# Attention context packed by DMAs and scaled on GpSimd in place of TensorE transposes, with another order at the head

## The chip, the core and the metric

The kernel runs on one core of one Trainium2 chip. The metric is the device time of one execution in microseconds (us). TensorE (PE) multiplies matrices into PSUM, VectorE (DVE) and ScalarE (ACT) read PSUM and SBUF, GpSimd (POOL) reads and writes SBUF only, and DMAs are issued from the queues of SyncE (SP), ACT and POOL. Each engine runs its own instructions in the order in which they are written; semaphores make one wait for another.

## The reference

One layer with gated cross attention and a mixture of experts, on x of shape (4, 512, 256):

```python
q, k, v = heads(layernorm(x) @ Wq.T + bq), heads(ctx @ Wk.T + bk), heads(ctx @ Wv.T + bv)   # 16 heads of 16
attn = softmax(q @ k.T / 4)
x = x + tanh(g_xattn) * (merge(attn @ v) @ Wo.T + bo)
h = layernorm(x)
# the two best of 8 experts per row: silu(h @ fc1[:, :256]) * (h @ fc1[:, 256:]) @ fc2, weighted by softmax
moe = sum_of_two_experts(h)
x = x + tanh(g_ffn) * (moe + silu(h @ gate_w) * (h @ up_w) @ down_w)
```

The change touches `merge(attn @ v)`: the sum over keys of exp(score) times V, divided by the sum of exp(score), laid out so that it can be multiplied by Wo.

## The kernel before, in words

The program has five parts that follow each other on PE: the head (V, K and Q of the four batches, lines 1271 to 1296), attention in 16 groups of four heads (four groups for a batch), the output projection and router of the batches (the tail of attention and the first part of the shared network), the experts, and the rest of the shared network.

A group runs in four steps, one for each block of 128 keys. In a step PE computes four plain score blocks whose maxima DVE takes for a group ahead (L1245, L783), four score blocks from which the maxima are already subtracted (L1461), which ACT turns into exp (L665), and the product of the exps of the step before with V (L1333). V carries one extra column of ones for each head, so the product holds 16 channels and the sum of exps of each of four heads in rows 0 to 16, 32 to 48, 64 to 80 and 96 to 112 of PSUM bank 6. Once a group is done:

- `out_copy` (L647) copies bank 6 to the SBUF tile OT, of which there are two;
- `out_transpose` (L1343) turns OT on PE with four 128x128 transposes into PSUM bank 7. It stands in the second step of the next group;
- `denominators` and `head_out` (L851, L858) divide on DVE, rows by rows, into CH, whose rows are tokens;
- when a batch has its four groups, `ctx_transpose` (L1369) turns CH back with eight transposes, `ctt_first` (L653) and `ctt_second` (L874) copy the result, and `out_projection` (L1381) multiplies it by Wo.

The maxima of the next group travel once per group from `max_transpose` (PE, L1254) over `m_first` (ACT, L608), `m_second` (DVE, L794) and two small DMAs of SP (`load_max`, L348) into the operand of L1461.

The last six steps (group 14, steps 2 and 3, and group 15) have no plain score blocks; the functions `tail(n)` of PE and DVE put the output projection, the second layernorm (`residual`, `statistics`, `normalised`), the transposes of its result (`h2_transpose`, L1391), the router and the choice of experts (`choose`, lines 946 to 954) in their place. After them come `rank`, which needs `choose`, the last `out_transpose` and the shared network (`gate_up`, L1508). POOL computes rstd for the layernorms (L514) and later scatters the rows to their experts (L521). The expert weights fc1 and fc2 are loaded from SP's queue in groups 2 to 9 (lines 379 and 382).

At the head PE first runs WARM matmuls on ones (L1212), then V of batch 0 (L1274), K of batch 0 (L1296), the transposes of the normalised x of batch 0 (L1222), half of V of batch 1 and Q of batch 0. The normalised x comes from the DMA of x over DVE and POOL (L761, L485, L772).

## Time and profile before

| | |
|---|---|
| median of 3 runs | 472.59 us (472.25 to 473.52) |
| the profiled execution | 472.72 us, of which its span is 471.0 us |
| granted TensorE clock over the span | 1.00 of full speed |
| busy | PE 98%, DVE 72%, ACT 54%, POOL 25% |
| groups 1 to 13 of attention | 11.97 us each |

The profile records one execution. A busy share is an average over parts with different limits, so a part is judged by its own rows: by what each engine does in it and by what ends the idle time. Matmuls are pipelined: the record of one runs into the next, so that the cost of a piece of work on PE is read from the distance between starts, not from the duration of the record. A float32 matmul shows as two records. DMA time from issue to landing is given with the DMA issues.

### The profile page before, as it was taken

Reading aid. Unit: us, or ns where it says so; the run is one execution under the profiler, and the core shown is the slowest. Engines: PE = TensorE matmul, PEld = TensorE weight load, DVE = VectorE, ACT = ScalarE, POOL = GpSimd, SP = SyncE. Lnnn points to the kernel's source line nnn. Section 1 sums busy time; section 2 is a strip of 40 time slices with the busy share of each in tenths; the row PEclk is TensorE's granted clock in tenths of the full one; section 3 lists DMA queues with packets and bytes.
Section 4 is the critical chain, followed back from the end, with each engine's and each line's share of the span. In section 5 each row is a group of like instructions: output and inputs, shape, how many; then the busy total and the mean of one; then the engine's idle time right before and its main releaser. Section 6 shows DMA issues by size and latency. Waiting matters only on the chain.

```text
span 471.0 us, 8176 instructions
## 1 busy us (share of the span) xinstructions
PE 461.0 (98%) x2394; PEld 224.0 (48%) x2394; DVE 338.2 (72%) x858; ACT 255.6 (54%) x544; POOL 118.3 (25%) x143
## 2 busy tenths in 40 slices
PE   8999999999999999999999999999999999999997
PEld 7564433333333323333356564665555555555745
DVE  1888898888888888888846876654665656642574
ACT  2664477777777777777765212113666667631110
POOL 5494486000000000000000277640333223332000
DMA  7668762966565655320000032232332333211931
GB/s 247 214 182 227 193 202 69 201 138 134 136 134 137 134 136 134 92 69 1 3 1 2 1 112 85 94 102 59 92 88 82 86 86 91 82 55 48 361 113 60
DMA packets 47532, 52.80 MB, mean 112 GB/s; under 512 B 8640, under 2 KB 39744, under 8 KB 47488
## 3 DMA queue, kind: packets, MB, share of 16 engines
q1 hardware_dynamic: 42688, 41.75, 34.1%
q0 software_dynamic: 3168, 8.69, 5.2%
q10 hardware_dynamic: 1632, 1.84, 1.2%
q8 instruction: 20, 0.33, 0.3%
q14 instruction: 24, 0.20, 0.2%
HBM read 34.52 MB, written 17.60 MB: 111 GB/s over the span
## 4 chain that ended last, share of the span: by engine, by line
PE 84%; DVE 6%; DMA 4%; SPq 3%; issue 1%; POOL 1%; ACT 1%; ACTq 0%; POOLq 0%; DVEq 0%
PE PS L1333 13%; PE PS L1245 12%; PE PS L1461 12%; PE PS L1508 10%; PE PS L1616 9%; PE PS L1635 5%; PE PS L1521 3%; PE PS L1611 3%; PE PS L1296 3%; PE PS L1381 3%; PE PS L1630 2%; DMA X<-in_x_dram 2%; PE PS L1343 2%; PE PS L1590 2%; PE PS L1598 2%
## 5 line engine op out<-in xcount | busy, mean ns | idle before, releaser
L783 DVE TENSOR_REDUCE nmax<-PS 128x1 f32<-128x512 f32 x256 | 161.6, 681 | 14.0 <-PE PS L1245 13.5
L665 ACT ACTIVATE R<-PS 128x512 f32<-128x512 f32 x256 | 133.0, 603 | 37.9 <-PE PS L1461 37.9
L1245 PE MATMUL PS<-R 96*128 96x512 bf16 x256 | 96.0, 381 | 1.1 <-DMA R<-k_parts 0.8
L1461 PE MATMUL PS<-R 98*128 98x512 bf16 x256 | 86.1, 379 | 0.8 <-DMA R<-mparts 0.5
L1333 PE MATMUL PS<-R 128*32 128x512 f32 x512 | 68.2, 605 | 0.0
L553 POOL DMA_INDIRECT token_y<-R,dest x34 | 32.6, 959 | 87.1 <-DVE R L1124 86.8
L1245 PEld LDWEIGHTS PS<-R 96*128 96x128 bf16 x256 | 24.7, 97 | 56.5 <-DVE nmax L783 39.4
L514 POOL TENSOR_TENSOR rstd<-var_eps,minus_half 128x4 f32<-128x4 f32 x4 | 4.1, 1024 | 186.4 <-DVE var_eps L766 186.3
L1616 PE MATMUL PS<-R 128*128 x100 | 47.3, 595 | 0.2 <-ACT R L739 0.2
L1461 PEld LDWEIGHTS PS<-R 98*128 98x128 bf16 x256 | 24.9, 97 | 40.0 <-ACT R L665 21.5
L684 ACT ACTIVATE R<-PS 128x512 f32<-128x512 f32 x16 | 9.6, 597 | 61.6 <-PE PS L1508 61.6
L1162 DVE TENSOR_TENSOR R<-R,PS 128x256 f32<-128x256 f32 x34 | 14.3, 421 | 33.3 <-ACT R L736 28.1
L521 POOL DMA_INDIRECT slot_x<-CH,pos x32 | 31.3, 977 | 12.9 <-issue 8.4
L1508 PE MATMUL PS<-R,wgate 128*128 128x512 f32 x64 | 30.3, 595 | 0.2 <-DVE R L912 0.2
L1508 PE MATMUL PS<-R,wup 128*128 128x512 f32 x64 | 30.2, 594 | 0.0
L736 ACT ACTIVATE R<-PS 128x256 f32<-128x256 f32 x34 | 13.0, 383 | 29.8 <-PE PS L1616 27.0
L1521 PE MATMUL PS<-wdown,R 128*128 128x256 f32 x128 | 29.1, 380 | 0.0
L1521 PEld LDWEIGHTS PS<-wdown,R 128*128 128x128 f32 x128 | 23.9, 190 | 4.3 <-issue 1.4
L1635 PE MATMUL PS<-fc,R 128*128 x100 | 25.6, 380 | 0.0
L1616 PEld LDWEIGHTS PS<-R 128*128 128x128 f32 x100 | 18.7, 190 | 14.3 <-issue 13.1
L723 ACT COPY R<-R 128x512 f32 x36 | 20.7, 629 | 5.1 <-issue 5.1
L489 POOL TENSOR_TENSOR R<-R 128x512 bf16<-128x512 f32 x16 | 18.7, 1171 | 17.3 <-ACT R L601 17.2
(173 smaller groups left out, 601.4 us busy)
## 6 DMA issues: line engine op xcount, KB each, us to landing
R<-q_parts SPq DMA_DIRECT2D x96, 64.0 KB, 3.3
R<-k_parts SPq DMA_DIRECT2D x96, 64.0 KB, 3.3
R<-in_fc_w_dram SPq DMA_DIRECT2D x16, 256.0 KB, 3.0
R<-token_y SPq DMA_DIRECT2D x4, 1024.0 KB, 10.2
R<-slot_x SPq DMA_DIRECT2D x25, 129.0 KB, 2.1
k_parts<-R SPq DMA_DIRECT2D x8, 384.0 KB, 3.4
q_parts<-R SPq DMA_DIRECT2D x8, 384.0 KB, 3.5
fc<-in_fc_w_dram SPq DMA_DIRECT2D x16, 128.0 KB, 3.7
```

Of the source, the lines that this page charges most:

```text
L521: nc.gpsimd.indirect_dma_start(slot_x, bass.IndirectOffsetOnAxis(ap=pos[:, t, k:k + 1], axis=0), CH[:, t, :], None).then_inc(scattered, 16)
L553: nc.gpsimd.indirect_dma_start(token_y, bass.IndirectOffsetOnAxis(ap=dest[:, j:j + 1], axis=0), YE[:, j % UN, :], None).then_inc(y_out[j % ...
L665: nc.scalar.activation(PT[:, kt, j, :], PS[:, (G * (TB * i + kt) + j) % 3, :], ACT.Exp).then_inc(exp_done, 1)
L723: nc.scalar.copy(FU1[:, g, c:c + 1, :], fc1[:, c, unit_expert(r), :]).then_inc(fu1_act, 1)
L783: nc.vector.tensor_reduce(nmax[:, i % 2, j * TB + qt:j * TB + qt + 1], PS[:, smax_bank(n), :], AX.X, ALU.max, negate=True).then_inc(max_re ...
L1245: mm(PS[:, smax_bank(n), :], QS[g][0:KS, j, qt * P:(qt + 1) * P], KST[g][0:KS, j, :], start=True, stop=True).then_inc(smax_done, 1)
L1333: last = mm(PS[32 * j:32 * j + VW, 6, :], VA[:, b * TB + kt, (g * G + j) * VS:(g * G + j) * VS + VW], PT[:, kt, j, :], start=(kt == 0), st ...
L1461: mm(PS[:, n % 3, :], KST[g][0:KM, j, kt * P:(kt + 1) * P], QS[g][0:KM, j, :], start=True, stop=True).then_inc(st_done, 1)
L1508: last = mm(PS[:, gu_bank(n, k), :], w[:, d, c * P:(c + 1) * P], H2T[:, d, b * S:(b + 1) * S], start=(d == 0), stop=(d == DC - 1))
L1521: last = mm(PS[:, down_bank(b, t), half * D:(half + 1) * D], HS[:, b % 2, c, t * P:(t + 1) * P], wdown[:, c, :], start=(c == 0 and half == ...
L1616: last = mm(PS[:, 1 + u, :], XGT[:, u, c * P:(c + 1) * P], fc1[:, c, e, :], start=(c == 0), stop=(c == DC - 1))
L1635: last = mm(PS[:, 5 + u, 0:D], HET[:, u, c * P:(c + 1) * P], fc2[:, c, e, :], start=(c == 0), stop=(c == IE // P - 1))
```

## The change

It removes `out_transpose`, `denominators` and `head_out` for the first 14 groups (TURNED) and all of `ctx_transpose` but four of its transposes (`last_transpose`), with `ctt_first` and three of the four `ctt_second`. In their place:

- `pack_out` on POOL's queue: four DMAs for a group, each with 16 rows of 512 numbers from OT to the packed tile CTX, which lies in CH;
- `load_sums` on SP's queue brings the sums of exps from OT to DENS as 128 rows of 16, `scale_of` takes the reciprocal on DVE, `store_scale` writes it to DRAM and `load_scale` reads it back, each row repeated for 16 partitions;
- `scale_context` on POOL multiplies CTX by it, once for two groups (seven times).

The loads of the expert weights move from SP's queue to POOL's, each behind the landing of the next group's maxima. The two layernorm halves, output projections, h2 transposes and the router of the tail take other places. At the head the context of batch 0 is loaded in halves, WARM is 11, and half of V of batch 1 stands ahead of the first transposes.

```diff
+    TURNED = GROUPS - 2
+    r_scr = nc.dram_tensor("o_scales", (TURNED, G, S), F32, kind="Internal").ap()
...
+        DENS = sb("DENS", [P, 2, G * TB])
+        SCALE = sb("SCALE", [P, 2, G * TB])
+        SCALES = W["v"][:, :, :].rearrange("p c d -> p (c d)")
+        CTX = CH[:, :, :].rearrange("p t d -> p (t d)")[:, 24:24 + TURNED // 2 * S].rearrange("p (n s) -> p n s", s=S)
+        LAST = W["k"][:, :, :].rearrange("p c d -> p (c d)").rearrange("p (q w) -> p q w", q=TB)
+
+        CTT = R4[:, 0:512]
...
-        WARM = 16
-
-        USERS = [("ctx_t", 0, 0), ("ctx_t", 0, 1), ("wo", 0, 0), ("wo", 0, 1), ("ctx_t", 1, 0), ("ctx_t", 1, 1),
-                 ("wo", 1, 0), ("wo", 1, 1), ("h2_t", 0, 0), ("h2_t", 0, 1), ("ctx_t", 2, 0), ("ctx_t", 2, 1),
-                 ("router", 0, 0), ("wo", 2, 0), ("wo", 2, 1), ("h2_t", 1, 0), ("h2_t", 1, 1), ("rank", 0, 0),
-                 ("router", 1, 0), ("ctx_t", 3, 0), ("ctx_t", 3, 1), ("rank", 1, 0), ("wo", 3, 0), ("wo", 3, 1),
+        WARM = 11
+
+        USERS = [("wo", 0, 0), ("wo", 0, 1), ("wo", 1, 0), ("wo", 1, 1), ("h2_t", 0, 0), ("h2_t", 0, 1), ("wo", 2, 0),
+                 ("router", 0, 0), ("wo", 2, 1), ("h2_t", 1, 0), ("h2_t", 1, 1), ("rank", 0, 0),
+                 ("router", 1, 0), ("ctx_t", 3, 1), ("rank", 1, 0), ("wo", 3, 0), ("wo", 3, 1),
...
-            sp.dma_start(CT[:, 0, :, :], ctxT[:, 0:S].rearrange("(c p) n -> p c n", p=P)).then_inc(ct_in[0], 16)
+            sp.dma_start(CT[:, 0, :, 0:S // 2], ctxT[:, 0:S // 2].rearrange("(c p) n -> p c n", p=P)).then_inc(ct_half, 16)
+            sp.dma_start(CT[:, 0, :, S // 2:S], ctxT[:, S // 2:S].rearrange("(c p) n -> p c n", p=P)).then_inc(ct_in[0], 16)
...
+            def load_sums(i):
+                sp.wait_ge(ot_ready, i + 1)
+                sp.dma_start(DENS[:, i % 2, :], OT[i % 2][DK:P:P // G, :].rearrange("j (q n) -> j q n", n=G * TB)).then_inc(den_in[i % 2], 16)
+
+            def store_scale(i):
+                sp.wait_ge(scale_ready, i + 1)
+                sp.dma_start(r_scr[i].rearrange("j (q n) -> (j q) n", n=G * TB), SCALE[:, i % 2, :]).then_inc(scale_out[i % 2], 16)
+
+            def load_scale(i):
+                sp.wait_ge(scale_out[i % 2], times(i))
+                if i == 0:
+                    sp.wait_ge(v_done, 2 * B)
+                wait(sp, ctx_scaled, i // 2)
+                sp.dma_start(SCALES[64 * (i % 2):64 * (i % 2 + 1), :],
+                             r_scr[i].unsqueeze(1).to_broadcast([G, DK, S])).then_inc(scale_in[i % 2], 16)
...
+                if 0 <= i - 1 < TURNED:
+                    load_sums(i - 1)
+                if 0 <= i - 2 < TURNED:
+                    store_scale(i - 2)
+                if 0 <= i - 3 < TURNED:
+                    load_scale(i - 3)
...
-                if 2 <= i < 2 + E:
-                    e = slice(i - 2, i - 1)
-                    for c in range(DC):
-                        sp.dma_start(fc1[:, c, e, :], fc1_w[e, c * P:(c + 1) * P, :].rearrange("e p n -> p e n"))\
-                          .then_inc(w_in["fc1"], 16)
-                    for c in range(IE // P):
-                        sp.dma_start(fc2[:, c, e, :], fc2_w[e, c * P:(c + 1) * P, :].rearrange("e p n -> p e n"))\
-                          .then_inc(w_in["fc2"], 16)
...
+                pool.wait_ge(wo_done, 2 * (b + 1))
+                nc.gpsimd.iota(CH[:, sl, D], [[2 * P, TB]], base=2 * P * TB * b, channel_multiplier=2,
+                               allow_small_or_imprecise_dtypes=True).then_inc(tokens_in, 1)
+
+            def load_expert(e):
+                e = slice(e, e + 1)
+                for c in range(DC):
+                    pool.dma_start(fc1[:, c, e, :], fc1_w[e, c * P:(c + 1) * P, :].rearrange("e p n -> p e n"))\
+                        .then_inc(w_in["fc1"], 16)
+                for c in range(IE // P):
+                    pool.dma_start(fc2[:, c, e, :], fc2_w[e, c * P:(c + 1) * P, :].rearrange("e p n -> p e n"))\
+                        .then_inc(w_in["fc2"], 16)
+
+            def scale_context(n):
+
+                for h in range(2):
+                    pool.wait_ge(ctx_in[h], 16 * G * (n + 1))
+                    pool.wait_ge(scale_in[h], 16 * (n + 1))
+                nc.gpsimd.tensor_tensor(CTX[:, n, :], CTX[:, n, :], SCALES, ALU.mult).then_inc(ctx_scaled, 1)
...
-            for b in range(B - 1):
-                rstd_second(b)
+            for j in range(4):
+                pool.wait_ge(qp_out[j], 16 * B)
+            def pack_out(i):
+
+                pool.wait_ge(ot_ready, i + 1)
+                for j in range(G):
+                    at = G * DK * (i % 2) + DK * j
+                    pool.dma_start(CTX[at:at + DK, i // 2, :], OT[i % 2][P // G * j:P // G * j + DK, :]).then_inc(ctx_in[i % 2], 16)
+
+            for i in range(1, GROUPS - 1):
+                pack_out(i - 1)
+                if 2 <= i < 2 + E:
+                    pool.wait_ge(m_in[(i + 1) % 2], 32 * ((i + 1) // 2 + 1))
+                    load_expert(i - 2)
+                if i >= 4 and i % 2 == 0:
+                    scale_context((i - 4) // 2)
+            rstd_second(0)
+            rstd_second(1)
+            scale_context(TURNED // 2 - 1)
+            rstd_second(2)
...
                 if b == 0:
+                    v_copy(1, 0)
                     xnt_copy(0)
-                    v_copy(1, 0)
                 second_part(b, 0)
...
                 act.wait_ge(pv_done, TB * (i + 1))
-                if i >= 2:
-                    act.wait_ge(ot_t, i - 1)
+                if 2 <= i < TURNED + 2:
+                    act.wait_ge(ctx_in[i % 2], G * times(i - 2))
+                    act.wait_ge(den_in[i % 2], times(i - 2))
+                if i >= TURNED + 2:
+                    act.wait_ge(ot_t, i - TURNED - 1)
                 nc.scalar.copy(OT[i % 2], PS[:, 6, :]).then_inc(ot_ready, 1)
...
+            def scale_of(i):
+
+                dve.wait_ge(den_in[i % 2], times(i))
+                if i >= 2:
+                    dve.wait_ge(scale_out[i % 2], times(i - 2))
+                nc.vector.reciprocal(SCALE[:, i % 2, :], DENS[:, i % 2, :]).then_inc(scale_ready, 1)
...
                 if n == 0:
-                    ctt_second(0)
-                if n == 1:
                     residual(0)
                     statistics(0)
                 if n == 2:
-                    ctt_second(1)
                     normalised(0)
-                if n == 3:
                     residual(1)
                     statistics(1)
+                if n == 3:
+                    h2t_second(0)
                 if n == 4:
-                    h2t_second(0)
-                    ctt_second(2)
                     normalised(1)
+                    logits_turned(0)
+                    residual(2)
+                    logits(0)
                 if n == 5:
-                    logits_turned(0)
-                    logits(0)
+                    statistics(2)
                     choose(0)
...
+                        n = TB * kt + qt - OUT_AT
+                        if n == 0 and 0 <= i - 2 < TURNED:
+                            scale_of(i - 2)
+                        if n == 0 and i > TURNED:
+                            denominators(i - 1)
+                        if n == 1 and i > TURNED:
+                            head_out(i - 1)
...
             value_rows(0, 1)
             chunk(0, 0)
             chunk(0, 1)
+            value_rows(1, 0)
             rows_transpose(0)
-            value_rows(1, 0)
...
-            def ctx_transpose(b):
-                pe.wait_ge(ctx_ready, NG * (b + 1))
-                for c in range(DC):
-                    bank_free("ctx_t", b, c)
-                    for t in range(TB):
-                        last = nc.tensor.transpose(PS[:, bank("ctx_t", b, c), t * P:(t + 1) * P],
-                                                   CH[:, b * TB + t, c * P:(c + 1) * P], ident[:, :])
-                    last.then_inc(ct_t, 1)
+            def last_transpose():
+                pe.wait_ge(ctx_ready, GROUPS - TURNED)
+                bank_free("ctx_t", B - 1, 1)
+                for t in range(TB):
+                    last = nc.tensor.transpose(PS[:, bank("ctx_t", B - 1, 1), t * P:(t + 1) * P], LAST[:, t, :], ident[:, :])
+                last.then_inc(ct_t, 1)
 
             def out_projection(b, halves=(0, 1)):
                 pe.wait_ge(w_in["o"], 16)
-                for c in range(DC):
-                    pe.wait_ge(ctt_ready[c], b + 1)
+                pe.wait_ge(ctx_scaled, min(DC * (b + 1), TURNED // 2))
+                if b == B - 1:
+                    pe.wait_ge(ctt_ready[1], 1)
...
                 if n == 0:
-                    ctx_transpose(0)
+                    out_projection(0)
                 if n == 1:
-                    out_projection(0)
+                    out_projection(1, (0,))
                 if n == 2:
-                    ctx_transpose(1)
+                    out_projection(1, (1,))
                 if n == 3:
-                    out_projection(1)
+                    h2_transpose(0)
+                    out_projection(2, (0,))
                 if n == 4:
-                    h2_transpose(0)
-                    ctx_transpose(2)
+                    router(0)
+                    out_projection(2, (1,))
+                    router_rows(0)
                 if n == 5:
-                    router(0)
-                    out_projection(2, (0,))
-                    router_rows(0)
-                    out_projection(2, (1,))
+                    h2_transpose(1)
...
-                    if kt == 1 and i:
+                    if kt == 1 and i > TURNED:
                         out_transpose(i - 1)
...
             gate_up(0, 0)
             router(1)
-            ctx_transpose(3)
+            last_transpose()
```

PE, from the values of group 14's first step to its third step (L1333 values, L1343 `out_transpose`, L1245 plain scores, L1461 scores, L1254 `max_transpose`, L1369 `ctx_transpose`), before:

```order
L1333 MATMUL PS<-R 32x512 x4
L1343 MATMUL PS<-ident,R 128x128 x4
L1245 MATMUL PS<-R 128x512
L1461 MATMUL PS<-R 128x512
L1245 MATMUL PS<-R 128x512
L1461 MATMUL PS<-R 128x512 x3
L1333 MATMUL PS<-R 32x512 x4
L1254 MATMUL PS<-ident,nmax 16x128
L1461 MATMUL PS<-R 128x512
L1369 MATMUL PS<-ident,CH 128x128 x8
L1461 MATMUL PS<-R 128x512 x3
L1333 MATMUL PS<-R 32x512 x4
```

PE, the same place now (L1391 values, L1299 plain scores, L1517 scores, L1309 `max_transpose`, L1438 `out_projection`):

```order
L1391 MATMUL PS<-R 32x512 x4
L1299 MATMUL PS<-R 128x512
L1517 MATMUL PS<-R 128x512
L1299 MATMUL PS<-R 128x512
L1517 MATMUL PS<-R 128x512 x3
L1391 MATMUL PS<-R 32x512 x4
L1309 MATMUL PS<-ident,nmax 16x128
L1517 MATMUL PS<-R 128x512
L1438 MATMUL PS<-w_o,CH 128x256 x8
L1517 MATMUL PS<-R 128x512 x3
L1391 MATMUL PS<-R 32x512 x4
```

The four transposes behind the values are gone, as in each of the 14 groups, and the output projection of batch 0 stands where the eight transposes of its context stood.

DVE, at the end of attention, from the choice of experts of batch 0 (L946 to L954 `choose`) over batch 2's residual and statistics (L881, L761 to L766) to the copy of batch 1's transposed rows (L892), before:

```order
L946 MAX mx<-LG 128x8 x4
L947 MAX_INDEX ix<-mx,LG 128x8 x4
L948 CAST ixf<-ix 128x8
L949 COPY CH<-ixf 128x4
L950 TENSOR_TENSOR OH<-io,ixf 128x64
L952 TENSOR_TENSOR OHS<-OH 128x32
L954 TENSOR_TENSOR PRE<-PRE,OHS 128x8 x4
L881 SCALAR_TENSOR_TENSOR X<-PS,tg,X 128x512 x2
L761 BN_STATS stats<-X 128x6 x4
L764 BN_AGGR mv<-stats 128x2 x4
L766 TENSOR_SCALAR var_eps<-mv 128x4
L892 COPY R<-PS 128x512
```

DVE, the same place now (L939 `residual`, L954 the router's logits, L815 to L820 `statistics`, L1004 to L1012 `choose`; the copy follows):

```order
L939 SCALAR_TENSOR_TENSOR X<-PS,tg,X 128x512 x2
L954 COPY LG<-PS 128x32
L815 BN_STATS stats<-X 128x6 x4
L818 BN_AGGR mv<-stats 128x2 x4
L820 TENSOR_SCALAR var_eps<-mv 128x4
L1004 MAX mx<-LG 128x8 x4
L1005 MAX_INDEX ix<-mx,LG 128x8 x4
L1006 CAST ixf<-ix 128x8
L1007 COPY CH<-ixf 128x4
L1008 TENSOR_TENSOR OH<-io,ixf 128x64
L1010 TENSOR_TENSOR OHS<-OH 128x32
L1012 TENSOR_TENSOR PRE<-PRE,OHS 128x8 x4
```

The residual and the statistics of batch 2 moved ahead of the choice of experts of batch 0.

POOL, in attention, two iterations of its new loop (L592 `pack_out`, L547 and L550 the weights of an expert, L558 `scale_context`); before, POOL had no instruction there:

```order
L592 DMA CH<-R 16x512 [waits ot_ready]
L592 DMA CH<-R 16x512 x3
L547 DMA R<-in_fc_w_dram 128x512 [waits m_in1]
L547 DMA R<-in_fc_w_dram 128x512
L550 DMA fc<-in_fc_w_dram 128x256 x2
L558 TENSOR_TENSOR CH<-CH,w_v 128x512 [waits ctx_in1,scale_in1,scale_in0,ctx_in0]
L592 DMA CH<-R 16x512 [waits ot_ready]
L592 DMA CH<-R 16x512 x3
L547 DMA R<-in_fc_w_dram 128x512 [waits m_in0]
L547 DMA R<-in_fc_w_dram 128x512
L550 DMA fc<-in_fc_w_dram 128x256 x2
```

Eight DMAs for a group, and one product for two groups, are new on POOL in groups 2 to 9; before and behind these it has the four packing DMAs alone.

## Rows read from the trace of the kernel before

**Rows 1.** Windows, one group: PE, PEld, DVE, ACT, POOL busy, clock, DMA share, GB/s.

```profile
117.00:129.00 12.00, 12.00 (x71) 3.73 (x70) 10.71 (x20) 9.02 (x19) 0.00 (x0) 1.00 0.59 133
```

**Rows 2.** Timeline, PE, one group: start us, us, engine, line, operation.

```profile
120.97 1.06 PE L1333 MATMUL PS<-R 128*32 128x512 f32 x8
...
123.82 1.07 PE L1333 MATMUL PS<-R 128*32 128x512 f32 x8
124.81 0.66 PE L1343 MATMUL PS<-ident,R 128*128 128x128 f32 x4
...
127.14 1.07 PE L1333 MATMUL PS<-R 128*32 128x512 f32 x8
...
128.37 0.27 PE L1254 MATMUL PS<-ident,nmax 128*16 128x128 f32 x1
...
131.76 0.59 PE L1461 MATMUL PS<-R 98*128 98x512 bf16 x2
```

**Rows 3.** Timeline, PE, the end of attention: in brackets idle time and its end.

```profile
236.61 1.04 PE L1369 MATMUL PS<-ident,CH 128*128 128x128 f32 x8
237.48 0.81 PE L1461 MATMUL PS<-R 98*128 98x512 bf16 x3
...
262.86 0.66 PE L1391 MATMUL PS<-ident,CH 128*128 128x128 f32 x4
264.05 0.66 PE L1391 MATMUL PS<-ident,CH 128*128 128x128 f32 x4 [0.54 <-DVE X L881]
264.80 0.38 PE L1416 MATMUL PS<-OHS,before 128*128 128x32 f32 x2
```

**Rows 4.** Timeline, DVE, the end of attention.

```profile
260.46 0.37 DVE L946 MAX8 mx<-LG 128x8 f32<-128x8 f32 x4
...
263.25 1.41 DVE L881 SCALAR_TENSOR_TENSOR X<-PS,tg,X 128x512 f32<-128x512 f32 x2
264.69 1.40 DVE L761 BATCH_NORM_STATS2 stats<-X 128x6 f32<-128x256 f32 x4
...
266.62 0.69 DVE L892 COPY R<-PS 128x512 f32<-128x512 f32 x1
```

**Rows 5.** Timeline, PE, the head.

```profile
1.33 5.94 PE L1212 MATMUL PS<-ones 128*128 128x128 f32 x32 [1.33 <-POOL minus_half L454]
7.11 3.62 PE L1274 MATMUL PS<-w_v,R 128*128 128x256 f32 x16
...
15.05 1.09 PE L1222 MATMUL PS<-ident,R 128*128 128x128 f32 x8 [0.89 <-DVE R L772]
...
17.71 3.60 PE L1296 MATMUL PS<-R,w_q 128*128 128x512 f32 x8
```

**Rows 6.** Timeline, ACT and its queue, the head.

```profile
0.80 0.48 ACTq L559 DMA_DIRECT2D w_v<-in_WvT_dram  x1
...
15.74 1.07 ACT L587 COPY R<-PS 128x512 f32<-128x512 f32 x2 [0.86 <-PE PS L1222]
```

**Rows 7.** DMA issues: queue, count, KB each, median us from issue to landing.

```profile
R<-mparts SPq DMA_DIRECT2D x32, 4.0 KB, 1.7
...
w_v<-in_WvT_dram ACTq DMA_DIRECT2D x1, 256.0 KB, 5.8
```

**Rows 8.** Groups by line and form, POOL: busy us, mean ns, idle before, releasers.

```profile
L521 POOL DMA_INDIRECT slot_x<-CH,pos x32 | 31.3, 977 | 12.9 <-issue 8.4 <-DVE pos L969 4.5
L489 POOL TENSOR_TENSOR R<-R 128x512 bf16<-128x512 f32 x16 | 18.7, 1171 | 17.3 <-ACT R L601 17.2
```

**Rows 9.** Groups by line and form, DVE.

```profile
L783 DVE TENSOR_REDUCE nmax<-PS 128x1 f32<-128x512 f32 x256 | 161.6, 681 | 14.0 <-PE PS L1245 13.5
```

**Rows 10.** Line 783 from 48 to 72 us: durations in ns, min/median/max.

```profile
L783 DVE TENSOR_REDUCE nmax<-PS x30: 669/680/693, 47.9 to 71.7; 128x1 f32<-128x512 f32 x30
```

**Rows 11.** Timelines, SP's queue and PE, the way of the maxima.

```profile
128.96 1.15 SPq L348 DMA_DIRECT2D R<-mparts  x2
...
168.31 0.60 PE L1461 MATMUL PS<-R 98*128 98x512 bf16 x2 [0.50 <-DMA R<-mparts]
```

71 lines of the change are left out of this document (27 added, 44 removed).

## The prediction

> **What bounds the kernel now.** I read the windows first, then the timeline of PE through one group, then the two ends of the attention part, and the waits last. In a group PE is busy in 12.00 of 12 us at full clock, DVE in 10.71 and ACT in 9.02, and POOL does nothing [rows 1]. A busy PE may still be a PE that waits inside a pipelined record, so the steps decide. From values to values a step takes 2.85 us (120.97 to 123.82); the step that holds the four output transposes takes 3.32 (123.82 to 127.14) [rows 2]. The plain step is the same work without the transposes, and nothing in it waits. So PE is the bound in the groups, and what leaves PE's queue there is gained whole. At the end of attention this is no longer so: PE stalls for DVE between the two halves of a transposition [rows 3], and DVE works there without a pause from `choose` to the copy [rows 4]. At the head PE waits for the normalised x [rows 5].
>
> **The change part by part.** All sums are made against the profiled execution, 472.72 us with a span of 471.0; it lies 0.13 above the median of 472.59.
>
> *Output transposes.* Fourteen groups lose 3.32 - 2.85 = 0.47 us each on PE: 6.6 us. The bounds are close, since the plain step is in the trace; the step could only become longer if another engine takes over. DVE loses a reciprocal and a product per group and gets one reciprocal of 128x16, so it stays under its 10.71 us against a new group of 11.5. ACT keeps its copy of bank 6 and its 9.02 us. The copy gets a new wait: the packing DMAs and the load of the sums of two groups before must have landed. Behind the copy on ACT stand the exps, and PE waits for these. There are almost two groups, some 23 us, between the two copies, so the wait is free as long as POOL's queue keeps its pace.
>
> *POOL's queue.* It gets four packing DMAs and, in groups 2 to 9, four loads of weights per group, and half a product of 128x512. No plain DMA of POOL is in the trace. The nearest row is its indirect DMA: 0.98 us each and 0.30 of issue (8.4 us in 28), so 1.28 [rows 8]. Eight make 10.2; the product, at the 1.17 us of POOL's 128x512 subtraction, adds 0.6; 10.8 us fit into 11.5. From below a DMA could cost the 0.48 us that an issue takes on ACT's queue [rows 6]; from above 1.28 plus a whole reduce of DVE, 0.68 [rows 9], if each had to wait one out: 1.96. I take 1.28, the row of the same engine. Where POOL is late, the slack of the copy covers it: POOL ends its packing about 12 us into the next group and the copy that needs it comes about 23 us into it, less the landing.
>
> The other way round, POOL's work does not slow DVE where it matters: a reduce takes 681 ns over the whole run, in most of which POOL rests [rows 9], and 680 ns between 48 and 72 us, where POOL works [rows 10].
>
> Two DMAs of POOL follow each other in 1.28 us in these rows, whatever time they need to land [rows 8], so I keep the moved weight loads at nothing. The Trainium skill speaks against moving them (DMA: Bandwidth & Descriptors, SWDGE vs HWDGE vs iDMA): a plain transfer belongs on the queues of SP or ACT, GpSimd's is for what is irregular. Its section on the anatomy of one DMA gives about 2.0 us for the fixed part of a GpSimd DMA, most of it the receipt of the write; an estimate from that page, if POOL were held for all of it, is 16 us for eight, and POOL would be the bound. The trace does not agree with such a hold for indirect DMAs.
>
> *SP's queue.* It loses the four weight loads per group and gets three small DMAs (sums, scales out, scales in), each behind its own wait, all behind the maxima's two DMAs and ahead of the next group's loads, which have a group of slack. Cost nothing; without that cover it would be the next operand load that comes late.
>
> *End of attention.* Three sets of eight transposes leave PE ahead of `rank`: 0.87 us each (236.61 to 237.48), 2.6. The eight transposes of batch 1's rows took 1.94 us (262.86 to 264.80) because of a stall of 0.54 on `residual` [rows 3]; unbroken they take 0.87 too, and `residual` of batch 2 now comes before: 1.1 more. Against that DVE now has the statistics of batch 2 ahead of `choose` of batch 0. From the last output projection of batch 2 on, DVE needs half a residual (0.72), the statistics (264.69 to 266.62: 1.93), `choose` (260.46 to 263.25: 2.79) and, as I put it, 0.4 for the logits' copy and the handovers: 5.8 us [rows 4]. PE has in the same time three scores (0.74, 237.48 to the values at 238.22), values (0.99, as 123.82 to 124.81), a score (0.25), eight transposes (0.87) and values again (0.99): 3.8 us. So a stall of 2.0 us is new in front of `rank`. Net 2.6 + 1.1 - 2.0 = 1.7 up to there. Behind it four more transposes and two short waits of PE on DVE go in part, as DVE's own chain starts earlier; I give them 0.7 (0 to 1.2). Together 2.4, from 1.5 to 4.5 if the new stall does not come.
>
> *Head.* PE would reach the transposes of x at 15.05 - 0.89 = 14.16 without waiting. Transposes and half of V last from 15.05 to 17.71, of which 0.87 is transposes, so this half of V is 1.79; put ahead it fills the wait, and PE comes to the transposes at 15.95 less what the start gains. V's weights land at 0.80 + 5.8 = 6.6 [rows 6, 7], V started at 7.11, and five of 16 warm-up products (5.94 us) are gone [rows 5]: the start gains 0.5 at least, and more if the smaller first half lets the weights land earlier. The last of ACT's two copies ends at 16.81, 1.76 behind the transposes' start [rows 6]. Q then starts between 16.81 (x itself is not earlier) and 17.2, against 17.71: 0.5 to 0.9, taken as 0.7, and nothing if the weights are later than now.
>
> Sum: 6.6 + 2.4 + 0.7 = 9.7 us. 472.72 - 9.7 = 463.0, and 462.9 on the scale of the median.
>
> **Rivals.**
> *POOL's queue is too slow.* If a DMA of POOL costs c, a group costs 8c + 0.6 against 11.5, over eight groups. The lag minus the slack of the copy (23 - 1.7 - 8c, by the times above) is 72c - 108.5: from c = 1.51 us ACT's copy waits, from c = 1.64 the whole gain of 9.7 is gone, and at the upper bound of 1.96 the kernel is 32.6 - 9.7 = 23 us slower, 496. For it speaks that the trace has no plain DMA of POOL, against it the 1.28 of the nearest row, 15% under the point where it begins. Its price is steep, so it is the case on the other side. This is where the rule of the Trainium skill named above (DMA: Bandwidth & Descriptors) would lead, as a mechanism of this kernel.
> *The maxima come late.* From `max_transpose` (128.37) to the first score that needs the result (131.76) PE has 3.39 us [rows 2], and the second of the two DMAs, issued at about 129.5, lands 1.7 later, at 131.2 [rows 7, 11]: half a microsecond is spare, and once PE did wait 0.50 [rows 11]. This stretch loses no work of PE, so the spare time stays, but POOL's DMAs now run in it. If they delay the small DMAs by 1.0 us, 14 groups lose 0.5 each: 7 us back, 470.0.
> *The stall before `rank` does not come*, because DVE's steps overlap better than I add them: 2.0 less, 460.9.
> *PE's room is taken by DVE*, and the groups keep 11.97 us: only head and tail remain, 469.5. Against it, DVE reduces four blocks in 2.5 us of a step of 2.85.
>
> **How the numbers follow.** I give 70% to the forecast (own range 461.8 to 464.5), 10% to the missing stall, 10% to late maxima in some measure, 3% to DVE and 7% to POOL's queue, of which 5 end slower. The range for 8 in 10 takes in the forecast, the missing stall and part of the late maxima: 460.5 to 466.5. A difference under 0.3% (1.4 us) can't be told from none by a measurement of this kernel. Faster 0.93, same 0.02, slower 0.05.
>
> **What would show it.** Right: groups of 11.5 us with every step at 2.85; POOL's iteration under 11.5 with idle time before its packing; ACT's copy of bank 6 released by PE, not by a DMA; a stall of about 2 us before `rank` ended by `choose`; Q of batch 0 at about 17.0. Wrong: PE waiting for the maxima's DMAs in many groups, ACT's copy waiting for POOL's DMAs, or a group that stays near 12 us with DVE as the one waited for.

## The result, and the profile after

The changed kernel takes 502.47 us (median of 10 runs, 495.87 to 505.82), the kernel before in the same comparison 472.42: a ratio of 1.059, 95% interval 1.055 to 1.064. Forecast were 462.9 us. The profiled execution took 503.79 us, its span is 502.1. Here and below a median is that of all runs, while a ratio leaves out the executions that took over 1.5% longer than the fastest of their kernel, so that the two need not agree to the digit.

The windows that answer to [rows 1] show it at once. Columns as there: length in us, then the busy time of PE, PEld (PE's weight loads), DVE, ACT and POOL, the granted clock, the DMA share and GB/s. The share counts a packet whole in the window in which it starts, so in a short window it can pass 1.

```profile
96.00:108.00 12.00, 8.68 (x33) 2.28 (x34) 4.67 (x8) 4.67 (x9) 4.13 (x8) 0.72 0.50 137
108.00:120.00 12.00, 12.00 (x69) 3.43 (x68) 10.79 (x20) 9.50 (x20) 4.12 (x8) 1.00 0.47 92
120.00:132.00 12.00, 6.58 (x35) 1.79 (x34) 5.47 (x10) 4.90 (x11) 1.11 (x3) 0.88 0.78 129
```

In the first and the third of these stretches PE stands still for 3.3 and 5.4 us, and the clock of the stretch is below full. All engines idle together there (the windows of 1 us below), so it is no engine that is waited for. The waits name it (engine, line, what was waited for: us in total, times, longest):

```profile
POOL R L547 <- DMA R<-mparts: 74.1, 8, 12.2
...
PEld PS L1517 <- DMA R<-mparts: 29.5, 7, 6.3
```

It is the small DMA that brings the maxima into the operands, 4 KB. In [rows 7] it takes 1.7 us; now, for line 361, from issue to landing:

```profile
DMA to landing us min/median/max: 1.6/2.1/8.1
```

ACT copies the first half of each group's maxima once per group, so the starts of that copy are a clock of the groups (timeline of ACT, only this line):

```profile
68.67 0.26 ACT L670 CAST mparts<-PS 16x128 bf16<-16x128 f32 x1 [0.67 <-PE PS L1309]
80.15 0.26 ACT L670 CAST mparts<-PS 16x128 bf16<-16x128 f32 x1 [0.67 <-PE PS L1309]
91.63 0.26 ACT L670 CAST mparts<-PS 16x128 bf16<-16x128 f32 x1 [0.67 <-PE PS L1309]
110.50 0.26 ACT L670 CAST mparts<-PS 16x128 bf16<-16x128 f32 x1 [0.67 <-PE PS L1309]
121.98 0.26 ACT L670 CAST mparts<-PS 16x128 bf16<-16x128 f32 x1 [0.67 <-PE PS L1309]
141.53 0.26 ACT L670 CAST mparts<-PS 16x128 bf16<-16x128 f32 x1 [0.67 <-PE PS L1309]
...
257.58 0.26 ACT L670 CAST mparts<-PS 16x128 bf16<-16x128 f32 x1 [0.67 <-PE PS L1309]
```

A group that does not wait takes 11.48 us, as forecast (11.5). But the third interval is 18.87 and the fifth 19.55, and so on: of the 13 intervals up to the start at 257.58, five are 18.9 to 19.6 long and one 12.10. Together they are 39.7 us over 11.48. Without them the profiled execution of 503.79 would take 464.1, where the sum of the forecast gives 463.0 for it: the forecast misses this one thing and, as run 14 shows, little else. 7.4 of the 39.7 us lie in the first long interval (91.63 to 110.50) and 31.6 in the four others; the experiments tell the two apart.

One such wait on PE, followed by what it does to the clock (timeline of PE; then windows of 1 us, whose last three numbers are clock, DMA share and GB/s):

```profile
123.40 1.07 PE L1391 MATMUL PS<-R 128*32 128x512 f32 x8
...
130.65 1.03 PE L1517 MATMUL PS<-R 98*128 98x512 bf16 x2 [5.42 <-DMA R<-mparts]
...
132.90 1.94 PE L1391 MATMUL PS<-R 128*32 128x512 f32 x8
```

```profile
122.00:123.00 1.00, 1.00 (x6) 0.41 (x5) 1.00 (x3) 1.00 (x3) 0.00 (x0) 1.00 1.11 155
...
128.00:129.00 1.00, 0.00 (x0) 0.00 (x0) 0.00 (x0) 0.00 (x0) 0.00 (x0) 1.00 0.60 139
129.00:130.00 1.00, 0.00 (x0) 0.00 (x0) 0.00 (x0) 0.00 (x0) 0.00 (x0) 0.55 0.64 129
130.00:131.00 1.00, 0.35 (x1) 0.13 (x2) 0.00 (x0) 0.00 (x0) 0.11 (x1) 0.50 0.58 144
```

While PE idles, the granted clock falls from 1.00 to 0.50, the level of 1.2 GHz, and the next eight `values` take 1.94 us where they took 1.07. PE's waits for this DMA are 26.3 us in six; the other 13 of the 39.7 us are work at the lower level.

The DMA was issued in time. SP's queue, and POOL, which issues the expert weights when the maxima have landed (start, us, line):

```profile
110.78 1.44 SPq L361 DMA_DIRECT2D R<-mparts  x2
...
113.49 0.58 SPq L377 DMA_DIRECT2D w_v<-o_scales  x1
...
122.26 1.19 SPq L361 DMA_DIRECT2D R<-mparts  x2
```

```profile
113.63 1.10 POOL L547 DMA_DIRECT2D R<-in_fc_w_dram  x2 [7.24 <-DMA R<-mparts]
...
130.89 1.10 POOL L547 DMA_DIRECT2D R<-in_fc_w_dram  x2 [12.16 <-DMA R<-mparts]
```

Issued at 122.26 and just after, both DMAs are in only at about 130.6. At that moment the DMA engines are still full: a share of 1.11 at 155 GB/s in the window of 122 above, with loads that were issued from 113.5 on. The kernel before has the same loads and weights, and they are through in some 8 us (its windows of 1 us):

```profile
120.00:121.00 1.00, 1.00 (x9) 0.25 (x7) 1.00 (x3) 1.00 (x3) 0.00 (x0) 1.00 0.99 379
...
123.00:124.00 1.00, 1.00 (x9) 0.28 (x10) 1.00 (x3) 1.00 (x3) 0.00 (x0) 1.00 0.97 163
...
127.00:128.00 1.00, 1.00 (x9) 0.16 (x8) 1.00 (x3) 1.00 (x3) 0.00 (x0) 1.00 0.29 34
```

The share is down to 0.29 before its next maxima are issued at 128.96 [rows 11]. That was the cover I did not look at: some 1.6 us between the end of one group's loads and the next group's maxima.

POOL's queue is not slow. Line 592, the packing DMAs: duration on POOL in ns (min/median/max), and the landing:

```profile
L592 POOL DMA_DIRECT2D CH<-R x56: 484/487/771, 78.2 to 265.3; - x56
...
DMA to landing us min/median/max: 1.7/2.7/10.2
```

So 0.49 us against my 1.28. Head and end of attention answer to [rows 5] and [rows 3] (PE):

```profile
17.07 3.70 PE L1354 MATMUL PS<-R,w_q 128*128 128x512 f32 x8 [0.78 <-ACT R L649]
```

```profile
294.73 0.41 PE L1473 MATMUL PS<-OHS,before 128*128 128x32 f32 x2 [1.61 <-DVE PRE L1012]
...
295.67 2.95 PE L1563 MATMUL PS<-R,wgate 128*128 128x512 f32 x4
```

Q of batch 0 starts at 17.07 (17.71 before), and `rank` waits 1.61 us for `choose` and its prefix.

### The profile page after: what moved, and what is told of

Same layout as the page of the kernel before. It is cut to its first block, busy times and chain, and to the rows that moved or that the text cites. A ratio compares the mean times of both kernels' runs of the same rounds, so it can differ in the third digit from the quotient of the medians.

```text
span 502.1 us, 8079 instructions
## 1 busy us (share of the span) xinstructions
PE 464.9 (93%) x2300; PEld 216.1 (43%) x2300; DVE 333.1 (66%) x841; ACT 255.7 (51%) x540; POOL 172.5 (34%) x241
## 4 chain that ended last, share of the span: by engine, by line
PE 76%; DMA 11%; DVE 6%; SPq 3%; issue 1%; POOL 1%; ACT 1%; ACTq 0%; DVEq 0%; POOLq 0%
PE PS L1391 12%; PE PS L1299 11%; PE PS L1517 11%; PE PS L1563 10%; PE PS L1671 9%; DMA R<-mparts 8%; PE PS L1690 4%; PE PS L1576 3%; PE PS L1666 3%; PE PS L1438 3%; PE PS L1354 2%; PE PS L1685 2%; PE PS L1645 2%; DMA X<-in_x_dram 2%; PE PS L1653 1%
## 5 line engine op out<-in xcount | busy, mean ns | idle before, releaser
L1517 PE MATMUL PS<-R 98*128 98x512 bf16 x256 | 91.0, 400 | 26.6 <-DMA R<-mparts 26.3
L1299 PE MATMUL PS<-R 96*128 96x512 bf16 x256 | 100.5, 399 | 1.4 <-DMA R<-k_parts 1.2
L1391 PE MATMUL PS<-R 128*32 128x512 f32 x512 | 72.5, 640 | 0.0
L1299 PEld LDWEIGHTS PS<-R 96*128 96x128 bf16 x256 | 25.6, 100 | 76.1 <-DVE nmax L837 47.2
L1517 PEld LDWEIGHTS PS<-R 98*128 98x128 bf16 x256 | 25.1, 101 | 67.7 <-DMA R<-mparts 29.5
L592 POOL DMA_DIRECT2D CH<-R x56 | 27.7, 501 | 36.1 <-ACT R L712 36.1
L547 POOL DMA_DIRECT2D R<-in_fc_w_dram x16 | 8.9, 557 | 74.1 <-DMA R<-mparts 74.1
```

Of the source, the lines that this page charges most:

```text
L592: pool.dma_start(CTX[at:at + DK, i // 2, :], OT[i % 2][P // G * j:P // G * j + DK, :]).then_inc(ctx_in[i % 2], 16)
L1299: mm(PS[:, smax_bank(n), :], QS[g][0:KS, j, qt * P:(qt + 1) * P], KST[g][0:KS, j, :], start=True, stop=True).then_inc(smax_done, 1)
L1391: last = mm(PS[32 * j:32 * j + VW, 6, :], VA[:, b * TB + kt, (g * G + j) * VS:(g * G + j) * VS + VW], PT[:, kt, j, :], start=(kt == 0), st ...
L1517: mm(PS[:, n % 3, :], KST[g][0:KM, j, kt * P:(kt + 1) * P], QS[g][0:KM, j, :], start=True, stop=True).then_inc(st_done, 1)
```

## Experiments

Four theories stood at the start. W: the expert weights on POOL's queue run beside the operand loads (the q and k parts of a later group, on SP's queue). S: the round trip of the scales. P: the packing DMAs. T: the sum of them, with a threshold.

**Run 1. The weights back on SP's queue.**

```diff
 # POOL, per group
-    pool.wait_ge(m_in[(i + 1) % 2], ...)
-    load_expert(i - 2)
 # SP, behind load_max(i + 1) and the scales
+    for c in range(DC): sp.dma_start(fc1[:, c, e, :], ...)
+    for c in range(IE // P): sp.dma_start(fc2[:, c, e, :], ...)
```

> The changed kernel with the expert weights back on SP's queue, at the place where the kernel before has them; packing and scales stay. Theory W (the weights on POOL's queue run beside the operand loads, both finish late, and the maxima's DMAs stand behind them): PE waits for R<-mparts in at most two groups, the profile's stalls of 5 us go, and the time is 460 to 468. Theory S (the round trip of the scales, with its 64-byte pieces and the spreading load of 128 KB) or theory P (the packing DMAs): the stalls stay, 490 to 505.

478.26 us, ratio 1.013 (1.010 to 1.015); PE waits 8.8 us in seven for the maxima, 3.1 at most. That was in the shortest of its four executions, 473.93. Between the two theories: 24 us better, yet waits stay. The first long interval is still 16.40 us, while none of the others is over 13.0.

**Run 2. The kernel before with only the weights on POOL.**

```diff
 # before.py: the same lines, the other way round
-    for c in range(DC): sp.dma_start(fc1[:, c, e, :], ...)
+    pool.wait_ge(m_in[(i + 1) % 2], ...)
+    load_expert(i - 2)
```

> The kernel before with only the expert weights moved to POOL's queue, each behind the landing of the maxima as in the changed kernel. Theory W: stalls of some us on R<-mparts in groups 2 to 9, 485 to 500. Theories S and P: as before, 471 to 474.

472.17 us, ratio 1.000 (0.999 to 1.002). By itself the move costs nothing; W falls as a single cause. A window of 12 us of it shows the room it has left:

```profile
108.00:120.00 12.00, 12.00 (x73) 3.70 (x69) 10.71 (x20) 9.02 (x19) 2.12 (x4) 1.00 0.74 132
```

The share is 0.74 where the kernel before has 0.59 [rows 1], so the same bytes keep the engines busy longer, and PE hardly notices: the 13 intervals of the maxima's copy take 157.6 us together, 156.2 in the kernel before.

**Run 3. Without the round trip of the scales.**

```diff
-    load_sums(i - 1); store_scale(i - 2); load_scale(i - 3)   # SP
-    scale_of(i - 2)                                           # DVE
```

> The changed kernel without the round trip of the scales: no load of the sums, no reciprocal, no store and no spreading load; the packed context is multiplied by the weights of V that stand in that buffer, so the context is not divided by its sums. Theory S: the stalls go, 460 to 466. Theory W: 485 to 505 with stalls in the groups that load weights. Theory P: 485 to 505.

465.2 us, ratio 0.988 (0.983 to 0.993); PE's waits for the maxima are 3.0 us in all. As S said, though run 4 shows that it is not S alone.

**Run 4. Without the packing.**

```diff
-    pool.dma_start(CTX[at:at + DK, i // 2, :], OT[i % 2][...])
+    nc.gpsimd.memset(CTX[:, :, :], 0.01)   # once
```

> The changed kernel without its 56 packing DMAs; the context buffer is filled once with a constant instead, so the context is left out. Theory P: the stalls go, 460 to 466. Theories W and S: 485 to 505 with stalls.

476.42 us, ratio 1.002 (0.999 to 1.004). 26 us go with the packing too, so P and S are both parts, and T is the better name. What stays is above all the first long interval, 18.77 us; no other is over 13.3.

**Run 5. The maxima on ACT's own queue.**

```diff
-    load_max(i + 1)                        # SP
+    send_max(i + 1, 0, m1_ready)           # ACT, behind m_first
+    send_max(i + 1, 1, m2_ready)           # ACT, one exp later
```

> The changed kernel with the two DMAs of the maxima of groups 1 to 15 issued by ACT on its own queue; all else stays on its queue. Theory Q (the maxima only stand in line behind the operand loads in SP's queue, and the loads have a group of slack): they land within 2 to 2.5 us, PE's stalls go, and the time is 462 to 467. Theory E (the DMA engines themselves are the bound, whatever the queue): the maxima land late again or PE waits for the operand loads instead, 480 or more.

482.48 us, ratio 1.019 (1.014 to 1.024). The landing of these DMAs:

```profile
DMA to landing us min/median/max: 1.6/2.4/5.9
```

On a queue with nothing ahead of them they still take up to 5.9 us (profiled execution of 487.72): the DMA engines themselves are taken, as theory E has it. The time does not measure this. ACT now issues two DMAs in each group, and PE waits 7.1 us in 14 for ACT's exps (L727), which it does not do in the changed kernel; a group without a late DMA takes 12.15 us in place of 11.48, some 9 us in all. So the 20 us gained are the sum of a gain on the maxima and a new loss, and how much of the gain is SP's line and how much the longer group is not shown.

**Runs 6 and 7. The round trip in pieces.**

```diff
 # run 6
-    load_scale(i - 3)                      # 128 KB spread over 64 partitions
 # run 7
-    load_sums(i - 1); store_scale(i - 2); scale_of(i - 2)
+    sp.dma_start(r_scr..., W["v"][0:TURNED * G])   # once; load_scale stays
```

> The changed kernel without the spreading load of the scales (128 KB per group); sums are loaded, inverted and stored as before, and the context is multiplied by the weights of V in that buffer. Theory S1 (the spreading load is what holds the loads back): 463 to 467, as without the whole round trip (465.2). Theory S2 (the two DMAs of 64-byte pieces hold them): 485 to 500.

> The changed kernel without the load of the sums, the reciprocal and the store of each group; the spreading load stays and reads scales that are stored once (weights of V), so the context is not divided by its sums. S1: 485 to 500. S2: 463 to 467.

471.34 us without the spreading load (0.996, 0.994 to 0.999) and 479.44 without the two small DMAs (1.011, 1.008 to 1.015). The spreading load is the larger part, but each counts: taking away or moving any one of six things brought 20 to 37 us back of 40, so the pieces do not add up one by one. That fits a threshold. The first long interval has its own: it stays at 18.63 us without the spreading load, and falls to 11.96 without the small DMAs, where two others are 19.69 and 19.09.

**Run 8. The gathered scales.** Per group only the four rows of sums are stored; they are inverted and spread in three batches in groups 9 to 15.

```diff
-    load_sums(i - 1); store_scale(i - 2); load_scale(i - 3)
+    store_sums(i - 1)                      # OT rows -> DRAM, 4 x 2 KB
+    if i == 9: load_sums(0)                # groups 0-7, DVE inverts 128x128 in group 10
+    if i == 10: store_scale(0)
+    if i == 11: load_scale(0); load_scale(1)   # two products each, and so on
```

> The changed kernel with the round trip of the scales gathered: per group only the four rows of sums go out (4 pieces of 2 KB); they are inverted and spread in three batches in groups 9 to 15, when the operand loads and the expert weights are through. Theory T (it is the sum of the DMA work between two maxima; each piece that leaves helps): as without the round trip, 463 to 467, with at most three short waits for R<-mparts. Rival (the batches only move the stall to the groups 10 to 15, or out_projection waits for POOL's products): 468 to 480.

**Run 9. The same with the weights on SP's queue** (the edit of run 1).

> The same with the expert weights back on SP's queue. Theory T with the loads in one line: two to three us less than with the weights on POOL, 461 to 465, no waits over 1 us for R<-mparts in groups 3 to 9. If the queue of the weights does not matter by itself: the same time as with them on POOL.

475.01 (1.004, 1.001 to 1.007) and 471.36 (0.999, 0.997 to 1.001): run 8 lies in its rival's range, and both miss theory T's. The weights on SP's queue are 3.6 us better here, with intervals that do not overlap. In run 9 PE waits twice for long, 3.02 us behind the shared weights (1.5 MB, which SP loads in group 1) and 2.87 behind the spreading loads of group 11; in between the groups run clean but for one wait of 0.29:

```profile
97.55 1.04 PE L1553 MATMUL PS<-R 98*128 98x512 bf16 x2 [3.02 <-DMA R<-mparts]
...
218.53 0.60 PE L1553 MATMUL PS<-R 98*128 98x512 bf16 x2 [2.87 <-DMA R<-mparts]
```

So the first long interval, 17.33 us here, stands behind the shared weights.

**Run 10. The kernel before with a round trip of constant data added.**

```diff
+    sp.dma_start(DUMP, W["k"][16:P:P // G]...)     # 8 KB in 64-byte pieces
+    sp.dma_start(r_scr[i]..., SCALE)               # 8 KB
+    sp.dma_start(SCALES[...], r_scr[i - 1]...to_broadcast([G, DK, S]))
```

> The kernel before with three more DMAs in each of 14 groups behind the maxima, of the sizes and shapes of the changed kernel's round trip (sums 8 KB in 64-byte pieces, store 8 KB, spreading load 128 KB), of constant data that nothing uses. Theory S (the round trip alone stops the queue): 485 or more. Theory T (a sum; before had about 1.6 us between the end of its loads and the next maxima): 472 to 478, waits for R<-mparts of at most 2 us each.

483.79 us, ratio 1.026 (1.022 to 1.029): 12 us worse, close to S's number. But the long wait is a single one (timeline of PE):

```profile
101.63 1.03 PE L1479 MATMUL PS<-R 98*128 98x512 bf16 x2 [6.34 <-DMA R<-mparts]
```

It stands behind the shared weights, where SP also issues the maxima 1.43 us behind ACT's copy in place of 0.28, and its interval is 20.28 us long in place of 11.97: 8.3 of the 12 us. The four other waits are 0.2 to 1.5 us, as T said. So beside 1.5 MB of other loads these three DMAs are enough for a long wait in the kernel before too, and there T had put its threshold too high; in the other groups they are not.

**Run 11. The crowded stretches relieved.** On run 9: shared weights in group 14, the router's weights in group 0, spreading loads of the first two products in groups 10 and 11, spare rows in group 13.

```diff
-    if i == 1: wgate, wup, wdown
+    if i == 14: wgate, wup, wdown
-    if i == 11: load_scale(0); load_scale(1)
+    if i == 10: load_scale(0)
+    if i == 11: load_scale(1)
```

> The gathered scales with the expert weights on SP's queue, and three more things taken out of the crowded stretches: the three shared weights (1.5 MB) go from group 1 to group 14, the spreading loads of the first two products to groups 10 and 11 one by one, the filling of the spare rows to group 13. If the two stalls that were left there (3.0 us in front of the score of group 3, 2.9 in group 11, each with 4 us at the lower clock behind it) come from those loads, they go: 463 to 466. If some stall stays because the packing DMAs alone crowd the queue: 467 to 471.

466.68 us (463.1 to 470.81), ratio 0.985 (0.982 to 0.989). The stall at the shared weights is gone; one of 3.6 us stays, behind the spreading loads of groups 10 and 11 (profiled execution of 470.81, the longest of six).

**Run 12. The spreading load from 64 different rows.**

```diff
-    r_scr[i].unsqueeze(1).to_broadcast([G, DK, S])
+    wide[64 * (i % 2):64 * (i % 2 + 1), :]
```

> The changed kernel with the spreading load reading 64 different rows of DRAM (the weights of V, stored once) in place of 16 times each of four rows; bytes, pieces and target stay, the context is not divided by its sums. Where the spreading load keeps only a quarter of the engines busy because all its reads go to four rows, it gets faster (over 0.5 of the engines busy in the quiet groups 13 and 14, or over 200 GB/s) and the time falls under 490. Where it is the target (64 partitions of one tile, 2 KB each), it stays at a share of 0.25 and about 100 GB/s, and the time at 495 to 505.

471.23 us, ratio 0.999 (0.996 to 1.002): 31 us better with the same bytes, pieces and target. In a quiet stretch at the end, where two of these loads run alone (windows of 0.5 us):

```profile
249.00:249.50 0.50, 0.50 (x4) 0.35 (x3) 0.50 (x3) 0.00 (x0) 0.00 (x0) 1.00 0.44 74
249.50:250.00 0.50, 0.50 (x4) 0.20 (x2) 0.50 (x2) 0.06 (x1) 0.00 (x0) 1.00 0.53 189
...
250.50:251.00 0.50, 0.50 (x8) 0.00 (x0) 0.00 (x0) 0.50 (x3) 0.00 (x0) 1.00 0.55 184
```

and the changed kernel's own, alone:

```profile
262.50:263.00 0.50, 0.50 (x5) 0.11 (x2) 0.41 (x1) 0.23 (x2) 0.00 (x0) 1.00 0.24 94
```

A quarter of the 16 engines, against about half. The trace also keeps the start and the length of every packet: in the changed kernel's quiet stretch from 249 to 254 us the 64 packets of 2 KB of one spreading load never run more than four at a time, in run 12 up to 16 do. But two things changed in this run: which rows are read, and how the transfer is laid out (64 rows in place of 4 heads x 16 x 512).

**Run 13. The sums spread straight from SBUF.** No DRAM; DVE inverts 128x512 in every second group. Weights, shared weights and spare rows as in run 11.

```diff
-    load_sums(i - 1); store_scale(i - 2); load_scale(i - 3)
+    sp.dma_start(SUMS[n % 2][64 * h:64 * (h + 1), :],
+                 OT[h][DK:P:P // G, :].unsqueeze(1).to_broadcast([G, DK, S]))
+    nc.vector.reciprocal(SUMS[n % 2], SUMS[n % 2])
```

> No round trip through DRAM at all: one DMA per group spreads the four rows of sums straight from SBUF over 64 partitions, DVE inverts 128x512 of them in every second group, POOL multiplies; weights on SP's queue, the shared weights in group 14, the spare rows in group 13. If the cost of the spreading load was that 16 reads go to the same row of DRAM, reading from SBUF is quick (over 200 GB/s in the quiet groups) and no maxima come late: 461 to 465. If it is the 16-fold reading of one source whatever it is, the load stays at about 100 GB/s, waits for R<-mparts stay in groups 3 to 9, and the time is 468 to 480.

488.68 us, ratio 1.035 (1.032 to 1.037), for a reason that neither side named. The reciprocal (count, busy us, mean ns):

```profile
L897 DVE RECIPROCAL w_v<-w_v 128x512 f32<-128x512 f32 x4 | 13.4, 3344 | 0.0
```

It takes 3.34 us, and PE waits 2.23 for the maxima's reduces behind it. The groups are that much longer, so that nothing is learned on late maxima; in the quiet groups the load from SBUF had a share of 0.23 to 0.25 and 49 to 81 GB/s, and its packets again run at most four at a time (242.5 to 246 us), so DRAM is not what holds it to a quarter.

**Run 14. Every spreading load behind the last operand loads** (run 11 with them in groups 12 to 15).

```diff
-    if i == 10: load_scale(0)
-    if i == 11: load_scale(1)
-    if i == 12: load_sums(1); load_scale(2); load_scale(3)
-    if i == 13: store_scale(1); load_scale(4); load_scale(5)
+    if i == 12: load_sums(1); load_scale(0); load_scale(1)
+    if i == 13: store_scale(1); load_scale(2) ... load_scale(5)
```

> The gathered scales of the run before, with every spreading load behind the last operand loads (groups 12 to 15). If the one stall left there (3.6 us behind the spreading loads of groups 10 and 11) was theirs, it goes: 462 to 464.5, groups of 11.5 throughout. If out_projection now waits for POOL's products, or the sixth spreading load stands ahead of the last maxima: 465 to 470.

463.22 us (461.48 to 463.8), ratio 0.981 (0.979 to 0.982); PE waits once for the maxima, 0.3 us. This version computes the same and beats both kernels, by 8.6 and by 39 us.

**Runs 15 and 16. The layout alone.**

```diff
 # run 15
-    sp.dma_start(SCALES[64 rows], r_scr[i].unsqueeze(1).to_broadcast([G, DK, S]))
+    for j in range(G):
+        sp.dma_start(SCALES[at:at + DK, :], r_scr[i, j:j + 1, :].to_broadcast([DK, S]))
 # run 16, besides: the sums as four DMAs of 32 x 16
```

> The changed kernel with its one spreading load per group (4 heads x 16 x 512, the 4 heads outermost) written as four, one per head (16 x 512); bytes, source rows and the 16-fold reading of each are the same. Theory K (a DMA is shared out by its outermost dimension, so four heads keep 4 of 16 engines busy: the share of 0.25): the time falls to that with 64 different rows, 467 to 475, and the spreading in the quiet groups goes over a share of 0.25. Theory R (reading one row 16 times is slow): nothing changes, 495 to 505.

> The same, and the load of the sums too (4 rows x 32 x 16, the 4 rows outermost) as four DMAs of 32 x 16. Theory K: some us less than the run before, 464 to 471; if SP's queue now issues too late with six DMAs more per group, or the 64-byte pieces cost the same on any engine, no less than the run before.

Run 15: 474.98 us, ratio 1.002 (0.999 to 1.006). The same bytes from the same rows, each read 16 times: 27 us better. R falls, K's time holds. That one DMA became four is not the reason: run 12 has one, with 64 rows outermost, and is as fast. K's other sign did not come: in the quiet stretch the share stays at 0.21 to 0.27, but there SP takes 0.45 us to issue each of the eight pieces of 32 KB, which is some 73 GB/s, and 66 to 82 were moved, so the share can't tell. The packets can: from 245.5 to 249 us up to 11 run at a time, against four. The waits left:

```profile
PEld PS L1518 <- DMA R<-mparts: 12.8, 8, 3.8
...
PE PS L1518 <- DMA R<-mparts: 8.9, 8, 3.3
```

The first long interval is still there, 17.85 us (timeline of ACT); no other is over 13.2:

```profile
92.14 0.26 ACT L671 CAST mparts<-PS 16x128 bf16<-16x128 f32 x1 [0.67 <-PE PS L1310]
109.99 0.26 ACT L671 CAST mparts<-PS 16x128 bf16<-16x128 f32 x1 [0.67 <-PE PS L1310]
121.47 0.26 ACT L671 CAST mparts<-PS 16x128 bf16<-16x128 f32 x1 [0.67 <-PE PS L1310]
```

The landings bear K out. The two DMAs of a group's maxima land in 32 parts, 16 of each, and the trace has the time of every part. In the wait shown above, issued from 122.26 on, 24 parts are in by 126.45; the last eight, a quarter, land from 129.56 to 130.60. All four long waits behind the first have this gap, 1.6 to 3.1 us between the 24th and the 25th part. In run 15 it is nowhere above 0.1 us, in the kernel before nowhere above 0.02. Runs 8, 9, 11 and 14, which gather the spreading loads but keep each as one DMA, have it once each (1.8 to 2.4 us). That the late quarter sits on the same four engines as the spreading load is not recorded, since the trace does not name a packet's engine.

Run 16: 480.39, ratio 1.015 (1.013 to 1.018), worse than run 15. SP's queue now issues too late: its four loads of sums take 2.49 us in place of 0.6, and in eight groups the maxima are issued 0.8 to 2.4 us behind ACT's copy, where it is 0.28 in every group of the changed kernel.

## Why the prediction was wrong

**The step that failed** is the one on SP's queue: three small DMAs per group, "all behind the maxima's two DMAs and ahead of the next group's loads, which have a group of slack. Cost nothing". The loads have that slack. The maxima of the next group, which stand behind them, have half a microsecond, and I priced that half microsecond in the rival on late maxima for a delay of 1.0 us, on the grounds of POOL's DMAs. The delay is up to 6.4 us (a landing of 8.1 against 1.7). I looked at the durations of DMAs and at who issues them, never at the DMA share in small windows, where the kernel before has about 1.6 us of room per group. Into that room went 128 KB spreading and 128 KB packing, the weights came from a second queue beside the loads, and the group became half a microsecond shorter. In its place the runs show five long waits for the maxima and one of 0.45 us, 26.3 us together, which cost 39.7. The rival had the right mechanism and the right place, with 10% of the chance and a fifth of its price: 7 us against 39.7.

Of these the spreading load is the worst. As one DMA with four heads outermost it costs 27 us more than as four (run 15), and what goes with it are the four waits with the late quarter. The fifth stands behind the shared weights, which the prediction did not look at, and goes when they are moved (run 11). The Trainium skill has the rule (DMA: Bandwidth & Descriptors, Rules for kernel authors): a DMA runs on no more engines than its outermost dimension counts, and its section on why a DMA increments its semaphore by 16 adds that on SP's queue these are the lowest-numbered. The share of 0.24, the four packets at a time and run 15 agree; which engines these are the trace does not show. I did not weigh it. It takes company, though: run 1 keeps the one DMA and loses the four long waits too. How some 1.4 us on four engines (128 KB at the 94 GB/s of the quiet window) become a landing of 8 us in the crowd is not shown; that the packets of POOL's queue take turns on the same engines is only a guess.

**The moved weights** cost nothing alone (run 2), as forecast, and 24 us in company (run 1). Their cover was the same room, and in run 2 that room had nothing else in it.

**POOL's queue**: 0.49 us per plain DMA against 1.28 taken from the indirect one, 0.56 for the loads of weights. The rival of a slow queue was wrong from the bottom. The Trainium skill's 2.0 us of fixed cost (DMA: Bandwidth & Descriptors, Anatomy of one DMA) shows as landing, 1.7 us at least, not as time of POOL.

**The clock** was not in the prediction. After each of the five long waits (4.45 to 5.79 us) PE works 4.7 to 5.9 us at the lower level, 26.4 us in all. At half speed that is a loss of 13.2 us by estimate, the third of the 39.7 that is not waiting.

**What was right.** Run 14 is the change without its late maxima, with the scales gathered and three other loads in other places, and it lies at 463.2 where 462.9 were forecast. Its own sums against before, by the copy of the maxima (timeline of ACT of run 14, then of before) and the first product behind attention (PE, likewise):

```profile
68.50 0.25 ACT L709 CAST mparts<-PS 16x128 bf16<-16x128 f32 x1 [0.67 <-PE PS L1347]
79.98 0.25 ACT L709 CAST mparts<-PS 16x128 bf16<-16x128 f32 x1 [0.67 <-PE PS L1347]
...
218.07 0.25 ACT L709 CAST mparts<-PS 16x128 bf16<-16x128 f32 x1 [0.67 <-PE PS L1347]
```

```profile
68.85 0.25 ACT L608 CAST mparts<-PS 16x128 bf16<-16x128 f32 x1 [0.67 <-PE PS L1254]
225.07 0.25 ACT L608 CAST mparts<-PS 16x128 bf16<-16x128 f32 x1 [0.67 <-PE PS L1254]
```

```profile
255.75 0.41 PE L1511 MATMUL PS<-OHS,before 128*128 128x32 f32 x2 [1.60 <-DVE PRE L1050]
...
256.69 3.18 PE L1601 MATMUL PS<-R,wgate 128*128 128x512 f32 x4
```

```profile
265.71 1.88 PE L1508 MATMUL PS<-R,wgate 128*128 128x512 f32 x4
```

The head gives 0.35 us by the first copy (forecast 0.7; Q itself starts 0.78 earlier, but half of it is lost again up to here). Thirteen groups give (225.07 - 68.85) - (218.07 - 68.50) = 6.65, of which 0.7 is the wait of before in [rows 11] with what it brought, in a group of 12.64 us; the rest is 6.0, where the forecast has 0.47 for each, 6.1. From there to the first product (265.71 - 225.07) - (256.69 - 218.07) = 2.0, with the fourteenth group's share in it (forecast 0.5 and 1.7; the forecast's other 0.7 come behind). The bounds of that term in the prediction, 1.5 to 4.5, do not follow from its parts, which give 1.7 to 4.9; nothing hangs on it. The stall before `rank` came, 1.60 against 2.0. Its price is higher than its length: the clock falls there too, and the first two products take 3.18 and 2.32 us in place of 1.88 each. About as much comes back behind it, so that the spans, 471.0 and 462.1, differ by 8.9 where 9.0 were gained up to the first product. That 463.2 comes out so near to 462.9 is in part luck. Against the kernel before in its own comparison, 471.83, the gain is 8.6 us, where 9.7 were forecast; the head gave half of its term, and the wait of before, which was not in the sum, made up for that.

## What to carry to other kernels

A transfer with half a microsecond to spare is priced by what the DMA engines still have to do when it is issued, not by its own duration: look at the DMA share in windows of 1 us between two of them, and add the new bytes there. Count how many engines a DMA can use by its outermost dimension: a broadcast of few sources as one DMA for each source, so that its copies are outermost, gained 27 us here (run 15). Side traffic with late use (scales, weights of a later stage) belongs where the queue is empty; the same work moved there (run 14), with the expert weights back on SP's queue and the shared weights late, turned +30 us into -8.6.

## What was not expected of the hardware

- A stall of PE costs more than its length: 26.3 us of waits made 39.7, and the 1.6 us before `rank` made the two products behind it 1.7 us longer.
- DVE's reciprocal of 128x512 takes 3.34 us, five times its reduce of the same size [rows 9].
- The same weights from POOL's queue kept the DMA engines busy for 0.74 of a group where SP's queue needed 0.59, without any effect on the time as long as there was room (run 2).
